# PSUM banks of the running-maximum scores in a decoder layer's start-up iterations

**Profile.** The page is one execution under the profiler, slowest core; times in us unless marked ns, Lnnn a source line. Parts: engine busy times, 40 slices in busy tenths (PEclk is TensorE's granted clock), DMA queues, the critical chain, the costliest instruction groups (busy, mean ns, idle before and its releaser), DMA issues. The chain is left out here.

```text
span 1379.3 us, 32249 instructions
## 1 busy us (share of the span) xinstructions
PE 1248.7 (91%) x9654; PEld 920.5 (67%) x9655; DVE 871.4 (63%) x2382; ACT 775.8 (56%) x1626; POOL 416.3 (30%) x591
## 2 busy tenths in 40 slices
PE   2689999999999999999999888889999999999990
PEld 2334555555555555555554467889999999999990
DVE  2667888888888888888888574234434444343444
ACT  1055667676767676767675771545555555555554
POOL 4112333333334343434342332132222222222223
PEclk8689999999999999999999899989999999999995
DMA  5234323333332323232322413656666666666656
GB/s 145 91 102 145 93 91 97 94 97 95 95 96 91 99 92 100 84 107 78 114 66 75 154 58 104 219 146 203 198 192 192 198 204 200 195 190 193 203 138 251
DMA packets 107378, 185.69 MB, mean 135 GB/s; under 512 B 34992, under 2 KB 75184, under 8 KB 97040
## 3 DMA queue, kind: packets, MB, share of 16 engines
q1 hardware_dynamic: 93504, 165.38, 37.1%
q0 software_dynamic: 13776, 19.09, 6.5%
HBM read 126.21 MB, written 32.45 MB: 115 GB/s over the span
## 5 line engine op out<-in xcount | busy, mean ns | idle before, releaser
L1033 ACT ACTIVATE b_arena<-p_pe 128x1024 f32<-128x1024 f32 x256 | 261.6, 1022 | 246.9 <-PE p_pe L847 243.2
L1256 DVE TENSOR_REDUCE b_nmx<-p_pm 128x2 f32<-128x1024 f32 x256 | 311.7, 1218 | 48.9 <-PE p_pm L842 48.6
L842 PE MATMUL p_pm<-b_halves 32*128 32x512 f32 x1024 | 193.3, 453 | 47.5 <-DVE b_nmx L1256 35.4
L683 POOL DMA_INDIRECT sums<-b_vx,b_kept x71 | 114.5, 1613 | 344.8 <-DMA sums<-b_vx,b_kept 311.0
L847 PE MATMUL p_pe<-b_halves 32*128 32x512 f32 x1024 | 190.2, 447 | 4.6 <-ACT b_arena L1033 4.6
L842 PEld LDWEIGHTS p_pm<-b_halves 32*128 32x128 f32 x1024 | 79.6, 188 | 150.2 <-DVE b_nmx L1256 90.6
L913 PE MATMUL p_pv<-b_w_high,b_hidden_high 128*128 x568 | 165.3, 291 | 0.0
L915 PE MATMUL p_pv<-b_w_high,b_hidden_low 128*128 x568 | 160.9, 283 | 0.0
L914 PE MATMUL p_pv<-b_w_low,b_hidden_high 128*128 x568 | 160.0, 282 | 0.0
L1060 ACT ACTIVATE b_vx<-p_pe,b_b 128x128 f32<-128x128 f32 x280 | 79.8, 368 | 117.7 <-PE p_pe L897 117.7
L897 PE MATMUL p_pe<-b_x2t,b_arenaf 128*128 128x128 f32 x1120 | 132.6, 277 | 12.0 <-DVE b_x2t L1309 8.9
(11 more groups left out here) (171 smaller groups left out, 2261.9 us busy)
## 6 DMA issues: line engine op xcount, KB each, us to landing
b_arenaf<-in_w SPq DMA_DIRECT2D x71, 1024.0 KB, 5.0
b_halves<-b_arena SPq DMA_DIRECT2D x128, 128.0 KB
b_xg<-sorted_x SPq DMA_DIRECT2D x71, 129.0 KB, 3.9
b_halves<-b_arena SPq DMA_DIRECT2D x32, 256.0 KB
b_phi<-in_phi SPq DMA_DIRECT2D x32, 256.0 KB, 2.9
b_arena<-in_w SPq DMA_DIRECT2D x8, 1024.0 KB, 5.5
values<-b_xg SPq DMA_DIRECT2D x32, 136.0 KB, 1.7
b_arena<-values SPq DMA_DIRECT2D x128, 34.0 KB, 2.4
```

The source lines that it names most:

```text
L683: pool.indirect_dma_start(sums, bass.IndirectOffsetOnAxis(ap=kept[:, t.r, 1:2].bitcast(U32), axis=0), yo[:, t.r % 2, :], None, bounds_chec ...
L842: done = nc.tensor.matmul(pm[:, i, :], q[peak.r][r, j * P:j * P + P], k[peak.r][r, :], start=first, stop=last)
L1033: act.activation(prob[:, c0:c0 + 2 * S], pe_[:, :, :].rearrange("p a s -> p (a s)"), ACT.Exp, scale=0.25).then_inc(s_exp, 1)
L1256: dve.tensor_reduce(nmx[:, peak.r % 2, c0:c0 + NJ + 1:NJ], pm[:, :, :], AX.X, ALU.max, negate=True).then_inc(s_red, 1)
```

**Old kernel.**

| | before |
|---|---|
| median of three runs | 1383.96 us (1381.27 to 1385.47) |
| profiled execution | 1381.05 us, span 1379.3 us |
| mean granted TensorE clock | 0.963 of full speed |
| TensorE busy in the span | 91% |
| VectorE, ScalarE, GpSimd busy | 63%, 56%, 30% |

**Computes.**

```
Q = (x @ wq + bq).reshape(B * 16, S, 16)        # K, V alike
scores = einsum('bqd,bkd->bqk', Q, K) / sqrt(16)
attn = softmax(scores, axis=-1)
ctx = einsum('bqk,bkd->bqd', attn, V).reshape(B, S, 256)
x = layernorm(x + layernorm(ctx @ wo + bo + x) * gamma + beta)
...                                             # cross-attention, experts
```

**Change tried.** While no unit is in soft (`soft.off < 0`), odd peak steps write the banks of `pe_` instead of `pm`, and a peak step waits for the reduction of two steps before instead of one. The maximum reads the banks that were written. From n = 0 on nothing differs, as both helpers then give the old banks and the old wait is used; the first step of n = 0 waits for all 16 reductions of units 0 and 1.

```diff
+        def both_pairs(soft):
+
+            return soft.off < 0
+
+        def peak_banks(soft, step):
+
+            return pe_ if both_pairs(soft) and step % 2 else pm
+
+        def soft_banks(soft, step):
+
+            return pm if both_pairs(soft) and step % 2 else pe_
...
                 j, pair = divmod(step, 2)
+                peaks, softs = peak_banks(soft, step), soft_banks(soft, step)
                 if peak.real():
...
-                    if not (peak.first() and step == 0):
+                    if not both_pairs(soft):
                         pe.wait_ge(s_red, at(8 * peak.n + step))
+                    elif not (peak.first() and step < 2):
+                        pe.wait_ge(s_red, at(8 * peak.n + step - 1))
...
-                            done = nc.tensor.matmul(pm[:, i, :], q[peak.r][r, j * P:j * P + P], k[peak.r][r, :], start=first, stop=last)
+                            done = nc.tensor.matmul(peaks[:, i, :], q[peak.r][r, j * P:j * P + P], k[peak.r][r, :], start=first, stop=last)
...
-                            done = nc.tensor.matmul(pe_[:, i, :], k[soft.r][r, j * P:j * P + P], q[soft.r][r, :], start=first, stop=last)
+                            done = nc.tensor.matmul(softs[:, i, :], k[soft.r][r, j * P:j * P + P], q[soft.r][r, :], start=first, stop=last)
...
-                        act.activation(prob[:, c0:c0 + 2 * S], pe_[:, :, :].rearrange("p a s -> p (a s)"), ACT.Exp, scale=0.25).then_inc(s_exp, 1)
+                        act.activation(prob[:, c0:c0 + 2 * S], soft_banks(soft, k // 2)[:, :, :].rearrange("p a s -> p (a s)"), ACT.Exp, scale=0.25).then_inc(s_exp, 1)
...
-                        dve.tensor_reduce(nmx[:, peak.r % 2, c0:c0 + NJ + 1:NJ], pm[:, :, :], AX.X, ALU.max, negate=True).then_inc(s_red, 1)
+                        dve.tensor_reduce(nmx[:, peak.r % 2, c0:c0 + NJ + 1:NJ], peak_banks(soft, k // 2)[:, :, :], AX.X, ALU.max, negate=True).then_inc(s_red, 1)
```

**Effect.** New time over old: 0.9933, so faster.

| | before | after |
|---|---|---|
| median | 1383.24 us (1378.38 to 1385.47, 5 runs) | 1374.99 us (1371.71 to 1375.63, 5 runs) |
| ratio, 95% interval | | 0.9933 (0.9911 to 0.9955) |
| profiled execution | 1381.05 us, span 1379.3 us | 1375.63 us, span 1373.8 us |
| mean granted clock | 0.963 | 0.962 |
| iteration -2 starts | 27.82 us | 27.83 us |

The kernel is faster by 0.67% by the ratio, about 9.3 us of 1383; the medians differ by 8.3 us. In the two traces iteration 0 starts 8.7 us earlier.

A forecast was written before the change was run, and what follows sets the result against it. Transfers of halves were taken to bound iterations -2 and -1: 5.3 + 4.6 = 9.9 us, perhaps 0.5 us more in each from earlier transposes, less something for the low clock; 9.5 us expected, so 1374.5 us, range 1371.5 to 1378.5.

The forecast's parts named there:

- The main cause: Iterations -2 and -1: with two pairs of banks matmuls run beside reductions; most of about 12 us of TensorE waits go.
- The forecast of 1374.5 us, 9.5 us less: Whole kernel: 1374.5 us, range 1371.5 to 1378.5 us; chance of faster by over 0.3% 0.87.
- That the gain would reach the end: From iteration 0 on: all of the 9.5 us reaches the end, since nothing later waits for a fixed time.
- The counter-case: Later in the kernel: granted clock, 0.963 on average, falls by a hundredth or so, giving about 1384 us; no separate chance.
- the transfers would be the next limit in both iterations: Iterations -2 and -1: the next iteration starts 2.24 us after the last transfer of its halves is issued.
- the clock a small matter: At 40 to 50 us: the low clock, 0.5, may keep TensorE a little behind the transfers; no separate size.
- 5.3 us from iteration -2: End of iteration -2: the next iteration could start at 43.4 us instead of 48.67, held by the transfers.
- 4.6 us from -1: End of iteration -1: iteration 0 could start 16.2 us after iteration -1 instead of 20.75, held by the transfers.
- some 0.5 us more in each from earlier transposes: Iterations -2 and -1: the transposes before the last transfers come perhaps 0.5 us earlier in each.

**Why the prediction was right, and which step of it missed.**

Here iterations -2 and -1 are the two start-up iterations on which the change acts. Each has eight score steps, four matmuls of TensorE whose maximum VectorE then takes in a reduction, and iteration 0 is the first that runs as before.

- **The main cause, shown.** While no unit was at its exponentials, TensorE and VectorE took turns on one pair of banks: matmuls of 0.73 or 1.22 us, then up to 1.44 us in which TensorE waited for the reduction, 12.3 us in the two iterations. With a second pair and a wait for the reduction of two steps before, the matmuls run beside the reduction, and 4.1 us of these waits are left; where two steps come side by side, as at 45.17 and 45.18 us, both together take 1.2 us, the time of one alone. With both pairs in use but the old wait put back, the kernel took 1384.09 us, 0.9996 of before (0.9980 to 1.0012): none of the gain is left without the later wait. The Trainium skill's "PSUM — Partial Sum Buffer" (Summary: rules for kernel authors) advises to give TensorE a different bank while another engine reads PSUM; the trace agrees in that some reductions now follow each other without a wait, but the run with the old wait shows that other banks alone bring nothing.
- **The forecast of 1374.5 us, 9.5 us less, held:** 1374.99 us, ratio 0.9933 (0.9911 to 0.9955), or 6 to 12 us. The change in iteration -2 alone and in -1 alone each gave a ratio of 0.9966, intervals 0.9950 to 0.9982 and 0.9944 to 0.9988, so the gain lies in both, as forecast. That the time came within 0.5 us of the forecast is in part luck: the five executions of the changed kernel lie between 1371.71 and 1375.63 us.
- **That the gain would reach the end, held.** From the start of iteration 0 to the end of the span six traces took 1309.2 to 1313.1 us, in no order that follows the gain. The two profiled spans differ by 5.5 us, though iteration 0 starts 8.7 us earlier, because the rest took 1313.1 after 1309.9 us; why is not shown, and a single pair of traces is too little to read 3 us from. The counter-case, that the granted clock would fall later and take the gain back, did not happen: 0.962 after 0.963.
- **The step that missed: that the transfers would be the next limit in both iterations, and the clock a small matter.** The forecast had 5.3 us from iteration -2 and 4.6 us from -1, both set by the last transfer of the next unit's operands and 2.24 us for it to land, and some 0.5 us more in each from earlier transposes. The traces gave 3.5 us and 5.2 us. The second was about right: there the transfers did hold the next start, 2.14 us after their issue, and the last was issued 13.41 us into the iteration instead of 13.91. The first fell short by 2.3 us, because iteration -2 ran at a granted clock of 0.50 throughout, that is 1.2 of 2.4 GHz. Its last transfer was issued 1.0 us later than before instead of 0.5 us earlier, and TensorE's own work held the next start another 0.9 us. So the transfers are no limit apart from the clock: the first of the transposes ahead of them follows a reduction of VectorE, and so TensorE's matmuls, and in iteration -2 of all six traces the last transfer was issued 5.13 us behind the start of that transpose (35.99 us before, 36.99 us after). That the clock makes this difference was shown by a run with extra matmuls that keep TensorE busy ahead of iteration -2: its score steps took 0.73 us instead of 1.22 at first, the iteration took 13.03 us instead of 17.35, and the next one began 2.14 us behind its transfer, at 43.17 us instead of 45.18. The sum of the forecast without the clock was 10.9 us (9.9 and twice 0.5), and it left 1.4 us of that for the clock; the traces gave 8.7 us, so 2.2 were needed.
- **What the pair of traces hides.** The 3.5 us compare an iteration -2 that ran in part at the higher clock (before) with one that did not (after). In two other executions it ran with the old wait and the lower clock throughout, and took 23.41 us both times; against these the 17.35 us are 6.1 us less. And the lower clock is no result of the change: with the change in iteration -2 alone, the same instructions ran in part at the higher clock, and the last score step began at 42.43 us instead of 45.17. What clock the stretch had in the executions that were only timed is not known.
- **What the forecast left out: the seam between iterations.** With both pairs the first step of iteration -1 runs beside the last step of -2 (45.17 and 45.18 us in the trace after). Where the banks change back, the last step and its reduction lie in between: 2.66 us from step to step with the change in -2 alone, 2.62 us at the start of iteration 0 with the change in -1 alone and 2.61 us there in the run with the extra matmuls. The Trainium skill's "TensorEngine Tiling (Array Packing)" (Key Properties) says that separate tiles of the array work independently; the trace agrees, as these two steps, on different row groups and in different banks, start 0.01 us apart.

**What to carry to other kernels.**

In a start-up or drain phase, look for buffers whose usual user is not yet, or no longer, at work: a second pair there took no new buffer here. Read its worth from the waits that it removes (12.3 us before, 4.1 us after) and from the limit that comes next: iteration 0 started 8.7 us earlier. Change the semaphore's count with the buffer, for the banks alone gave 0.9996. Bound the gain by the next limit at both of TensorE's clocks: the same iteration took 13.03 us at mostly the higher clock and 17.35 us at the lower. And before two traces of such a stretch are subtracted, compare the duration of one and the same matmul in both: iteration -2 gained 3.5 us at unlike clocks and 6.1 us at the same.

**What the runs showed of the hardware that was not expected.**

The same instructions of iteration -2, with one pair of banks, took 20.85 us in one execution and 23.41 us in another: up to the second score step at 31.83 us both started at the same times, within 0.01 us. From there four steps took 0.73 to 0.86 us in the one, the kernel before, and all stayed at 1.22 us in the other, the run with the change in -1 alone:

```profile
31.83 0.86 PE L842 MATMUL p_pm<-b_halves 32*128 32x512 f32 x4
```

```profile
31.83 1.22 PE L858 MATMUL p_pm<-b_halves 32*128 32x512 f32 x4
```

After the same work TensorE's clock rose in one execution and not in the other. The Trainium skill's "TensorE: Matmul & The Clock Gate" (Part 1) says that the point at which the clock rises varies from run to run, and that the clock has two states; the traces agree, with 1.22 and 0.73 us for one step and no lasting level between, and here the one clock rose at 31.8 us and the other not before 54.7 us.

The granted clock of a stretch isn't always to be trusted. In the run with the old wait the windows show 1.00 where TensorE's steps took 1.22 us, the duration that the change's trace has at 0.50:

```profile
36.00:45.00 9.00, 5.37 (x20) 2.99 (x19) 5.63 (x6) 0.93 (x3) 0.73 (x1) 1.00 0.46 146
45.00:61.00 16.00, 14.14 (x44) 8.66 (x44) 8.92 (x14) 0.67 (x1) 1.74 (x3) 1.00 0.04 14
```

The run with the change in iteration -1 alone also shows 1.00 in these stretches, with every score step at 1.22 us up to 51.23 us. The duration of a known matmul is the better witness.
